# A three-stage vision block on one core: normalising on GpSimd, other places for the router's jobs, and the tokenizer's last projections in two banks

## The chip, the cores and the metric

The kernel runs on one core of a Trainium2 chip. The metric is the device time of one execution in microseconds. A core has TensorE (PE in the rows, PEld for its weight loads), VectorE (DVE), ScalarE (ACT), GpSimd (POOL) and SyncE (SP, which here only issues transfers). PE writes to eight PSUM banks of 128 x 512 float32.

## The reference, cut to what matters

The input is an image of 2 x 64 x 64 tokens of 256 channels. Three stages follow each other:

```python
# tokenizer: 8x8 windows, 8 heads, rotary positions
q, k, v = split(xw @ qkv_w.T + qkv_b)
out = softmax(rope(q) * scale @ rope(k).T) @ v
h = out @ proj_w.T + proj_b                       # 2 x 4096 x 256, a class token is put in front
# layer 0, first half: phasor memories, gated retrieval
h = h + attn_ref(layernorm(h))
# layer 0, second half: a routed MLP
x = layernorm(h)
weights = x @ wr + br                             # one number for each of the 4097 tokens
_, idx = top_k(weights, 2048)
sel = x[idx[:2047]]
y = (gelu(sel @ w1 + b1) @ w2 + b2) * weights[idx]
h = h + x + scatter(y)                            # at the chosen tokens
```

So for each of the two images the 2047 tokens of highest weight have to be found, their rows gathered, pushed through the MLP (256 to 1024 to 256) and scattered back onto a base that every token gets.

## The kernel before, in words

The program is a row of blocks. At the end of each, all five engines meet at a barrier: `tokenizer`, `encoders`, `phasors`, `retrieval`, `feed_forward`. Within a block each engine has its own list of instructions in program order, and semaphores tie the lists together.

**`tokenizer`** runs over 64 tiles of 128 tokens in software-pipelined steps `s`. One step works on tile s for the q, k and v products, on tile s-5 for the scores, s-7 and s-8 for the transposed probabilities and their product with v, and on tile s-12 for the projection (`PROJ = 12`, L294). Steps 64 to 76 only empty the pipeline. q and k products go to the banks `ps_z[0]` and `ps_z[1]` in turn; the projection goes to `ps_proj`, the right half of one bank. ScalarE copies it to `h` (L461, `h_copied`), GpSimd adds the bias row (L407), and the next projection waits for ScalarE's copy. Every fourth projection also waits for `out_copied`, the copy of the attention output of its group's last tile (L450).

**`retrieval`** runs over the same 64 tiles (32 for each image) in steps of PE products, DVE statistics, ACT copies and six small GpSimd instructions that make `kq` for the next tile. During the second image's steps (s = 32 to 67) the function `extra` weaves in the **router** of the first image, whose jobs are placed by step number: eight rounds of a radix search (`compare`, `count`, a sum over partitions on PE, `narrow`), then `ties`, `ranks` (PLACES = 58), `places`, three thirds of `rows` (from ROWS = 60), GpSimd's `route_marks`, and `spots` (SPOTS = 63), 33 small matmuls on PE whose sums become the indices `idx`. `rows` builds a one-hot bfloat16 table 33 columns by 128, eleven columns at a time, one `tensor_scalar` each (L1450). `route_marks` is two GpSimd multiplications in one step (L1503). After the indices GpSimd issues two groups of four indirect transfers (L1546), which gather rows for the first and the second unit of the MLP. GpSimd's part of a step comes before `extra` of that step in its list, and `kq` of the next step stands behind both.

**`feed_forward`** does 8 units of 512 gathered tokens, four units for each image. In unit u PE runs, for eight column blocks c, six matmuls of 128 x 512 (`product`, L88 to L90) into a ring of four banks; ACT applies gelu (L1809) and makes the high part (L1784), DVE the low part (`low_hid`, L1689). Then PE transposes the next unit's normalised rows (`turn`, L1849), and multiplies by w2 in four quarters of 24 matmuls of 128 x 256 each. DVE's `low_xt`, `weigh`, `statistics` and `combine` belong to that second half. In units 0 to 4 ACT also does one `add_base` (L1521) for each c. The normalised rows `f_xn` are written by DVE (`normalise`, L1662): for unit 0 at once, for unit u+1 one after each of the `low_hid` of c = 1 to 4. GpSimd gathers rows for unit u+2 and scatters results (L1620).

The second image's router runs inside units 0 to 2. Its job k stands in a table by unit and column block, on DVE in front of `low_hid` of the block before, on PE in front of the matmuls of that block; "half" is PE's third quarter of the second half:

```python
JOBS = {(0, 3): 0, (0, 5): 1, (0, 7): 2, (0, HALF_WAY): 3, (1, 1): 4, (1, 3): 5, (1, 5): 6,
        (1, 7): 7, (1, HALF_WAY): 8, (2, 1): 9, (2, 7): 10}
```

Jobs 0 to 7 are the search rounds. Their sums go to `ps_t0`, the bank that `turn` also writes, so `turn` waits until the jobs in front of it have been read (`sums_read`).

Unit 0 begins with statistics, `normalise`, `moments`, `low_xt`, `weigh`, then the router's `weights`, `keys`, `compare`, `count` on DVE, and only then the statistics of unit 1, from which ACT takes a square root before its first gelu.

Of the kernel before, what the change touches and what calls it, by code (L numbers as in the profile page):

```python
# [92 lines left out]
def tokenizer(nc, g, a):  # L93


    with ExitStack() as ctx:
# [53 lines left out]

        def steps(eng, step):
# [27 lines left out]
        with nc.Block() as block:  # L179
# [50 lines left out]
            def _(pe):  # L230
                def step(s, i):
# [56 lines left out]
                    if live(s, PROJ):  # L288
# [4 lines left out]
                        for k in range(KC):  # L293
                            t = nc.tensor.matmul(ps_proj, o_t[:, turn(m), k, at:at + P], wproj[:, k, :], start=(k == 0), stop=(k == KC - 1))  # L294
# [134 lines left out]
            def _(act):  # L429
# [7 lines left out]
                def step(s, i):  # L437
# [22 lines left out]
                    if live(s, PROJ):  # L460
                        nc.scalar.activation(h[:, bass.ds((s - PROJ) * DIM, DIM)], ps_proj, ACT.Copy).then_inc(h_copied, 1)  # L461
# [482 lines left out]
def retrieval(nc, g, a, out):  # L944
# [7 lines left out]
    with ExitStack() as ctx:  # L952
# [32 lines left out]
        TIES, PLACES = ROUND_FROM + 2 * ROUNDS + 1, ROUND_FROM + 2 * ROUNDS + 2  # L985
# [31 lines left out]
        with nc.Block() as block:  # L1017
# [32 lines left out]
            def _(pool):  # L1050
# [279 lines left out]
def route_vector(nc, dve, g, f, ps):  # L1330
# [16 lines left out]
    def moments():  # L1347
# [9 lines left out]
        if b == 0:  # L1357
            V.tensor_copy(g["iota_b"], place_c[:, C_IOTA:C_IOTA + P])
# [107 lines left out]
def route_tensor(nc, pe, g, f, ps):  # L1466
# [21 lines left out]
    def spots():  # L1488
        pe.wait_ge(f["marks_ready"], 1)
# [60 lines left out]
def feed_forward(nc, g, a, out):  # L1550


    with ExitStack() as ctx:
# [50 lines left out]
        with nc.Block() as block:  # L1604
# [470 lines left out]
```

## Time and profile before

| what | us |
|---|---|
| median of 3 runs (1095.82, 1101.23, 1101.39) | 1101.23 |
| the profiled execution | 1098.44 |
| its span | 1096.6 |
| PE busy | 999.3 (91%) |
| DVE busy | 753.2 (69%) |
| ACT busy | 623.7 (57%) |
| POOL busy | 486.3 (44%) |
| mean granted TensorE clock over the span | 0.962 |

The span lies 1.84 us inside the profiled execution's own time. Matmul records overlap, so PE's busy share says that something was in its pipe and not that it ran at its peak. By the trace the tokenizer lasts until about 320 us, the encoders until about 626, the phasors until about 640, retrieval until 858 and the MLP to the end.

### The profile page before, as it was taken

What the parts mean: (1) busy time and instruction counts of PE and PEld (TensorE: products, weight loads), DVE (VectorE), ACT (ScalarE), POOL (GpSimd) and SP (SyncE); (2) the same over time, 40 slices, a digit from 0 to 9 for tenths busy, and PEclk for the clock granted to TensorE, in tenths of its full rate; (3) what the DMA queues carried; (4) which work ended last, traced back from release to release, by engine and by line L of the source; (5) the groups of instructions that cost most, each with busy time, mean ns of one, the idle gap of its engine ahead of it and who ended that gap; (6) DMA issues with size and microseconds to landing.
All of it is one profiled execution on the core that took longest, in us unless ns stands there. A gap on an engine that the chain in (4) does not pass through costs nothing. (4 is left out here: it accounts for less than half of the span.)

```text
span 1096.6 us, 29634 instructions
## 1 busy us (share of the span) xinstructions
PE 999.3 (91%) x10661; PEld 872.4 (80%) x10661; DVE 753.2 (69%) x2174; ACT 623.7 (57%) x1571; POOL 486.3 (44%) x842
## 2 busy tenths in 40 slices
PE   6899999999859999999999669999997479899996
PEld 5678888888649999999999648888876378788885
DVE  5989999999726866666666626667877577754542
ACT  5767777777534445554455635556655266677552
POOL 4668888888762223222223024444564302333311
PEclk9999999999989999999999869999999689899998
DMA  7111001100000000000000001114212212222100
GB/s 210 33 30 32 29 29 33 29 29 13 2 1 1 1 0 0 0 0 0 0 0 1 1 12 39 39 57 140 73 40 89 84 50 78 68 77 83 44 30 19
DMA packets 44229, 41.02 MB, mean 37 GB/s; under 512 B 4949, under 2 KB 41465, under 8 KB 44153
## 3 DMA queue, kind: packets, MB, share of 16 engines
q1 hardware_dynamic: 41080, 31.63, 9.0%
q0 software_dynamic: 3072, 8.39, 2.4%
q8 instruction: 46, 0.75, 0.3%
q14 instruction: 31, 0.25, 0.1%
HBM read 19.04 MB, written 20.98 MB: 36 GB/s over the span
## 5 line engine op out<-in xcount | busy, mean ns | idle before, releaser
L744 ACT ACTIVATE hid<-bank,enc_b 128x256 f32<-128x256 f32 (+1 forms) x231 | 109.1, 472 | 59.4 <-PE bank L90 59.4
L88 PE MATMUL bank<-xn_t,enc_w 128*128 128x256 f32 (+1 forms) x462 | 133.2, 288 | 1.5 <-DVE xn_t L627 1.5
L90 PE MATMUL bank<-xn_t,enc_w 128*128 128x256 f32 (+1 forms) x462 | 129.4, 280 | 0.0
L89 PE MATMUL bank<-xn_t,enc_w 128*128 128x256 f32 (+1 forms) x462 | 129.4, 280 | 0.0
L414 POOL TENSOR_TENSOR V<-V 128x512 f32<-128x512 f32 x64 | 82.8, 1294 | 58.1 <-DVE V L335 53.6
L705 POOL TENSOR_TENSOR e_agg<-e_agg,eps 128x2 f32<-128x2 f32 (+1 forms) x33 | 9.1, 275 | 199.3 <-DVE e_agg L612 199.3
L1620 POOL DMA_INDIRECT out<-f_res,idx x32 | 32.2, 1006 | 144.0 <-DVE f_res L1698 139.1
L88 PEld LDWEIGHTS bank<-xn_t,enc_w 128*128 128x128 f32 x462 | 87.8, 190 | 7.4 <-issue 5.5
L457 ACT ACTIVATE V<-bank 64x128 f32<-64x128 f32 x256 | 69.3, 271 | 41.4 <-PE bank L294 35.6
L90 PEld LDWEIGHTS bank<-xn_t,enc_w 128*128 128x128 f32 x462 | 88.0, 191 | 0.0
L89 PEld LDWEIGHTS bank<-xn_t,enc_w 128*128 128x128 f32 x462 | 87.8, 190 | 0.0
L1689 DVE TENSOR_TENSOR ffn_hid<-f_hid,ffn_hid 128x512 fp32r<-128x512 f32 x64 | 43.9, 690 | 45.9 <-ACT ffn_hid L1784 45.7
L1809 ACT ACTIVATE f_hid<-bank,th 128x512 f32<-128x512 f32 x64 | 43.9, 686 | 54.7 <-PE bank L90 54.7
L627 DVE TENSOR_TENSOR xn_t<-bank,xn_t 128x512 fp32r<-128x512 f32 (+1 forms) x33 | 22.6, 685 | 76.2 <-ACT xn_t L730 76.2
L88 PE MATMUL bank<-ffn_hl,ffn_hid 128*128 128x256 f32 x256 | 72.7, 284 | 0.3
L89 PE MATMUL bank<-ffn_hl,ffn_hid 128*128 128x256 f32 x256 | 72.4, 283 | 0.0
L90 PE MATMUL bank<-ffn_hl,ffn_hid 128*128 128x256 f32 x256 | 72.4, 283 | 0.0
L1158 PE MATMUL bank<-wout,y_t 128*128 128x257 f32 x260 | 69.8, 391 | 2.4 <-DVE tok_w L1241 1.2
L1071 POOL TENSOR_TENSOR kq<-trig,gg 128x40 f32<-128x40 f32 (+1 forms) x65 | 17.0, 261 | 121.3 <-PE bank L1133 106.2
L294 PE MATMUL bank<-V 128*128 128x256 f32 x256 | 66.7, 383 | 2.8 <-ACT h L461 1.9
L400 POOL TENSOR_TENSOR V<-V,sinv 128x512 f32<-128x512 f32 x64 | 66.9, 1046 | 4.7 <-DVE sinv L341 4.7
L446 ACT ACTIVATE V<-V 128x512 f32<-128x512 f32 x64 | 40.5, 632 | 44.6 <-DVE V L318 44.6
(324 smaller groups left out, 3308.6 us busy)
## 6 DMA issues: line engine op xcount, KB each, us to landing
V<-in_x_t SPq DMA_DIRECT2D x64, 128.0 KB, 2.2
rows<-h SPq DMA_DIRECT2D x16, 512.0 KB, 2.8
out<-h SPq DMA_DIRECT2D x16, 512.0 KB, 2.9
ffn_raw<-in_ffn_w SPq DMA_DIRECT2D x2, 1024.0 KB, 7.9
th<-in_enc_w SPq DMA_DIRECT2D x1, 896.0 KB, 6.1
V<-in_qkv_w SPq DMA_DIRECT2D x3, 256.0 KB, 3.6
r_h<-rows,idx POOLq DMA_INDIRECT x32, 2.9
out<-f_res,idx POOLq DMA_INDIRECT x32, 2.4
```

Source lines behind the costliest of these rows:

```text
L88: nc.tensor.matmul(out, lhs[HI], rhs[HI], start=start, stop=False)
L89: nc.tensor.matmul(out, lhs[HI], rhs[LO], start=False, stop=False)
L90: return nc.tensor.matmul(out, lhs[LO], rhs[HI], start=False, stop=stop)
L294: t = nc.tensor.matmul(ps_proj, o_t[:, turn(m), k, at:at + P], wproj[:, k, :], start=(k == 0), stop=(k == KC - 1))
L400: nc.gpsimd.tensor_tensor(rows, rows, sinv[:, :].unsqueeze(2).to_broadcast([P, HEADS, WTOK]), ALU.mult).then_inc(p_ready, 1)
L414: nc.gpsimd.tensor_tensor(qk_t[:, turn(i), j], rope_c[:, m], rope_s[:, m], ALU.add).then_inc(rope_added, 1)
L446: nc.scalar.activation(probs[:, m % 2], probs[:, m % 2], ACT.Exp, scale=SCALE).then_inc(exp_done, 1)
L457: t = nc.scalar.activation(v_half[c * WTOK:(c + 1) * WTOK, i % VBUF, w, :], ps_v[w * WTOK:(w + 1) * WTOK, c * P:(c + 1) * P], ACT.Copy)
L744: nc.scalar.activation(hid[:, c, 0:n], ring[c % RING][:, 0:n], ACT.Gelu, bias=b1[:, c:c + 1]).then_inc(gelu_done, 1)
L1158: x = nc.tensor.matmul(ps_w[:, 0:DIM + 1], y_t[:, m, k, :], wout[:, k, :], start=(k == 0), stop=(k == KC - 1))
L1689: nc.vector.tensor_tensor(hid_hl[:, LO, c, :], hid[:, c % RING, :], high(hid_hl[:, HI, c, :]), ALU.subtract).then_inc(hid_split, 1)
L1809: nc.scalar.activation(hid[:, c % RING, :], ring[c % RING][:, :], ACT.Gelu_apprx_tanh, bias=b1[:, c:c + 1]).then_inc(gelu_done, 1)
```

## The change

It has several parts. Nothing is left out of the computation.

1. Tokenizer: the twelve projections of steps 64 to 75 go to `ps_z[0]` and `ps_z[1]` in turn, and each waits for the ScalarE copy of the one before the last.
2. Retrieval: `ranks` and all that follows move one step later; `rows` is one `tensor_tensor` of 128 x 1408 for each third; the two `route_marks` stand in two steps; the first unit's gather follows the indices and the second unit's gather goes to the start of `feed_forward`.
3. MLP: GpSimd normalises units 1 to 7; DVE keeps unit 0. The factors of the base are made right after the reciprocal. In unit 0 the statistics of unit 1 come before `weigh` and the router's work. The router's jobs stand at other places, with a new place "late" (PE's fourth quarter).

```diff
+        def proj_of(s):
+
+            return ps_z[s % 2][:, 0:DIM] if isinstance(s, int) and s >= LAST else ps_proj
...
-                        after(pe, h_copied, s - PROJ)
+                        if isinstance(s, int) and s >= LAST:
+                            after(pe, z_moved, LAST)
+                            after(pe, rope_done, LAST)
+                        after(pe, h_copied, s - PROJ - (isinstance(s, int) and s > LAST))
...
-        TIES, PLACES = ROUND_FROM + 2 * ROUNDS + 1, ROUND_FROM + 2 * ROUNDS + 2
+        TIES, PLACES = ROUND_FROM + 2 * ROUNDS + 1, ROUND_FROM + 2 * ROUNDS + 3
...
-                    if s == ROWS:
-                        route_marks(nc, pool, g, f)
-                    if s == SPOTS:
+                    if ROWS < s <= ROWS + 2:
+                        route_marks(nc, pool, g, f, s - ROWS - 1)
+                    if s == SPOTS + 1:
                         gather(nc, pool, g, f, g["f_h"], 0)
-                    if s == SPOTS + 2:
-                        gather(nc, pool, g, f, g["f_h"], 1)
...
-        for c in range(part * third, (part + 1) * third):
-            n = V.tensor_scalar(at_row[:, c, :], g["iota_b"], f["row_of"][:, c:c + 1], None, ALU.is_equal)
-        n.then_inc(f["rows_ready"], 1)
+        at = slice(part * third, (part + 1) * third)
+        V.tensor_tensor(at_row[:, at, :], f["row_of"][:, at].unsqueeze(2).to_broadcast([P, third, P]),
+                        place_c[:, C_IOTA:C_IOTA + P].unsqueeze(1).to_broadcast([P, third, P]), ALU.is_equal).then_inc(f["rows_ready"], 1)
...
-        JOBS = {(0, 3): 0, (0, 5): 1, (0, 7): 2, (0, HALF_WAY): 3, (1, 1): 4, (1, 3): 5, (1, 5): 6, (1, 7): 7, (1, HALF_WAY): 8, (2, 1): 9, (2, 7): 10}
+        JOBS = {(0, 4): 0, (0, 7): 1, (0, HALF_WAY): 2, (0, LATE): 3, (1, 1): 4, (1, 4): 5, (1, 7): 6, (1, HALF_WAY): 7, (1, LATE): 8, (2, 1): 9, (2, 7): 10}
...
+                def normalise(u, m):
+
+                    pool.wait_ge(rstd_ready, u + 1)
+                    pool.wait_ge(xt_ready, u)
+                    pool.wait_ge(sw_ready, u)
+                    for i in range(UNIT):
+                        n = nc.gpsimd.tensor_scalar(xn[:, i, :], hc[:, m, i, :], ln_agg[:, i, 0:1], ln_rstd[:, i:i + 1], ALU.subtract, ALU.mult)
+                    n.then_inc(xn_ready, 1)
...
+                gather(nc, pool, g, g["route"][0], hc, 1)
                 for u in range(UNITS):
+                    if u + 1 < UNITS:
+                        normalise(u + 1, 1 - u % 2)
                     if u == 2:
-                        route_marks(nc, pool, g, f)
+                        for e in range(2):
+                            route_marks(nc, pool, g, f, e)
...
-                        for i in range(UNIT):
-                            normalise(0, 0, i)
+                        normalise_first()
+                        base_factors(0)
                         find["moments"]()
                         low_xt(0)
+                        statistics(1, 1)
+                        dve.wait_ge(raw_ready, 2)
+                        dve.wait_ge(xn_ready, 1)
+                        aggregate(1)
                         weigh(0, 0)
...
                         find["count"](0)
-                        statistics(1, 1)
-                        dve.wait_ge(raw_ready, 2)
-                        aggregate(1)
...
                             if c == 0:
                                 scale(u + 1)
-                            elif c <= UNIT:
-                                normalise(u + 1, 1 - m, c - 1)
+                                base_factors(u + 1)
...
                     route((u, HALF_WAY))
+                    route((u, LATE))
                     combine(u, m, 1)
```

Two places show how the lists change. First GpSimd's list from retrieval's last `kq` work to the first scatter of the MLP. Before:

```order
L1082 TENSOR_TENSOR ffn_hl<-ffn_raw,ffn_hl 128x256 [waits ffn_high]
L1546 DMA r_h<-rows,idx 128x256 [waits rows_stored0,spots_ready0]
L1546 DMA r_h<-rows,idx 128x256 x7
L1017 UNCONDITIONAL_BRANCH
L1612 UNCONDITIONAL_BRANCH [waits barrier_Pool_Activation_PE_DVE_SP_gather]
L1546 DMA r_h<-rows,idx 128x256 [waits f_xn_ready,f_base_done]
L1546 DMA r_h<-rows,idx 128x256 x3
L1620 DMA out<-f_res,idx 8194x256 [waits f_res_ready,base_stored0]
```

With the change:

```order
L1089 TENSOR_TENSOR ffn_hl<-ffn_raw,ffn_hl 128x256 [waits ffn_high]
L1505 TENSOR_TENSOR r_found<-r_in_tile,th 128x33x16 [waits tiles_ready0]
L1547 DMA r_h<-rows,idx 128x256 [waits rows_stored0,spots_ready0]
L1547 DMA r_h<-rows,idx 128x256 x3
L1024 UNCONDITIONAL_BRANCH
L1613 UNCONDITIONAL_BRANCH [waits barrier_Pool_Activation_PE_DVE_SP_gather]
L1547 DMA r_h<-rows,idx 128x256 x4
L1623 TENSOR_SCALAR f_xn<-r_h,f_agg,f_rstd 128x256 [waits f_sw_ready,f_xt_ready,f_rstd_ready]
L1623 TENSOR_SCALAR f_xn<-r_h,f_agg,f_rstd 128x256 x3
L1547 DMA r_h<-rows,idx 128x256 [waits f_xn_ready,f_base_done]
L1547 DMA r_h<-rows,idx 128x256 x3
L1630 DMA out<-f_res,idx 8194x256 [waits f_res_ready,base_stored0]
```

Four of the eight gathers in front of the barrier now stand behind it, the second mark stands right in front of the first gather, and four normalising instructions stand between the gathers of unit 1 and unit 2.

Second, DVE's list in unit 0 from `low_xt` on. Before:

```order
L1684 TENSOR_TENSOR f_xn_t<-bank,f_xn_t 128x512
L1676 SCALAR_TENSOR_TENSOR bias_wide,f_sw<-f_xn,th 128x256 [waits f_xn_ready]
L1676 SCALAR_TENSOR_TENSOR bias_wide,f_sw<-f_xn,th 128x256
L1676 SCALAR_TENSOR_TENSOR bias_wide,f_sw<-f_xn,th 128x256 [waits f_sums_done] x2
L1679 TENSOR_SCALAR f_sw<-f_sw,th 128x4 [waits f_sums_done]
L1363 RECIPROCAL th<-th 128x33 [waits std_ready1]
```

With the change:

```order
L1700 TENSOR_TENSOR f_xn_t<-bank,f_xn_t 128x512
L1659 BN_STATS f_raw<-r_h 128x6 [waits gathered1]
L1659 BN_STATS f_raw<-r_h 128x6 x3
L1664 BN_AGGR f_agg<-f_raw 128x2 [waits f_xn_ready,f_raw_ready]
L1664 BN_AGGR f_agg<-f_raw 128x2 x3
L1692 SCALAR_TENSOR_TENSOR bias_wide,f_sw<-f_xn,th 128x256 [waits f_xn_ready]
L1695 TENSOR_SCALAR f_sw<-f_sw,th 128x4 [waits f_sums_done]
L1366 RECIPROCAL th<-th 128x33 [waits std_ready1]
```

The eight statistics instructions of unit 1 come ahead of `weigh` and of all router work of the unit, and they wait for the gather that GpSimd now issues behind the barrier.

## Rows read from the trace of the kernel before

**Rows 1.** Stretches: from:to, length, busy us of PE, PEld, DVE, ACT, POOL, PEclk, DMA
```profile
829.10:833.66 4.56, 4.56 (x16) 3.75 (x17) 1.89 (x7) 2.11 (x7) 2.49 (x8) 0.63 0.00 0
...
866.26:890.92 24.66, 17.34 (x54) 13.03 (x55) 17.80 (x68) 14.45 (x27) 4.70 (x4) 0.77 0.14 44
890.92:918.89 27.97, 25.86 (x166) 22.69 (x167) 21.66 (x66) 18.49 (x33) 8.47 (x8) 1.00 0.23 76
918.89:951.67 32.78, 27.73 (x200) 24.83 (x201) 23.74 (x95) 18.42 (x33) 7.67 (x7) 0.91 0.14 49
1026.20:1050.25 24.05, 24.05 (x159) 21.78 (x157) 13.23 (x39) 15.46 (x25) 3.99 (x4) 1.00 0.06 22
```

**Rows 2.** Timeline at the tokenizer's end: start, us, what, [idle before <-releaser]
```profile
285.76 1.02 PE L294 MATMUL bank<-V 128*128 128x256 f32 x4
...
286.62 0.60 PE L247 MATMUL bank<-const,V 128*128 128x128 f32 x4
...
311.39 0.45 ACT L450 ACTIVATE V<-bank 128x128 f32<-128x128 f32 x2
...
318.06 1.10 PE L294 MATMUL bank<-V 128*128 128x256 f32 x4 [0.57 <-ACT h L461]
...
319.66 0.72 POOL L407 TENSOR_TENSOR h<-h,wide_proj 128x256 f32<-128x256 f32 x1 [0.94 <-ACT h L461]
```

**Rows 3.** Timeline of PE, POOL and DVE at retrieval's end
```profile
818.61 0.41 PE L1472 MATMUL bank<-th,const 128*128 128x33 f32 x2 [1.17 <-DVE th L1426]
829.10 0.33 PE L1117 MATMUL bank<-const,kq 128*128 128x128 f32 x1 [2.65 <-POOL kq L1077]
...
825.79 2.13 POOL L1503 TENSOR_TENSOR r_found<-r_in_tile,th 128x528 bf16<-128x528 f32 x2 [2.50 <-DVE r_in_tile L1443]
845.11 1.29 POOL L1546 DMA_INDIRECT r_h<-rows,idx  x1 [8.26 <-DVE idx L1461]
854.52 1.00 POOL L1546 DMA_INDIRECT r_h<-rows,idx  x1 [0.30 <-issue]
...
839.03 1.87 DVE L1450 TENSOR_SCALAR r_at_row<-th 128x128 bf16<-128x128 bf16 x11
852.84 0.42 DVE L1252 BATCH_NORM_STATS2 raw<-h 128x6 f32<-128x256 f32 x1
857.97 1.40 DVE L1645 BATCH_NORM_STATS2 f_raw<-r_h 128x6 f32<-128x256 f32 x4 [4.71 <-PEq L1017]
```

**Rows 4.** The page's transfer issues: the gathers, us from issue to landing
```profile
r_h<-rows,idx POOLq DMA_INDIRECT x32, 2.9
```

**Rows 5.** Timeline of ACT, PE and DVE in unit 0
```profile
860.36 1.38 DVE L1662 TENSOR_SCALAR f_xn<-r_h,f_agg,f_rstd 128x256 f32<-128x256 f32 x4
...
864.92 1.29 DVE L1684 TENSOR_TENSOR f_xn_t<-bank,f_xn_t 128x512 fp32r<-128x512 f32 x2 [2.01 <-ACT f_xn_t L1779]
...
873.14 0.30 ACT L1773 ACTIVATE f_std<-f_agg,eps 128x4 f32<-128x4 f32 x1 [6.18 <-DVE f_agg L1650]
...
882.00 0.61 PE L1477 MATMUL bank<-th,const 128*128 128x15 f32 x2 [4.85 <-DVE th L1393]
...
884.57 0.17 DVE L1398 SCALAR_TENSOR_TENSOR th<-bank,th 128x15 f32<-128x15 f32 x1
...
885.79 0.67 DVE L1393 TENSOR_REDUCE th<-f_in_tile 128x15 f32<-128x495 f32 x1
```

**Rows 6.** Timeline of POOL, DVE and PE in unit 2
```profile
937.33 3.03 POOL L1503 TENSOR_TENSOR f_found<-f_in_tile,th 128x528 bf16<-128x528 f32 x2 [1.17 <-DVE f_in_tile L1443]
...
939.32 1.18 DVE L1662 TENSOR_SCALAR f_xn<-r_h,f_agg,f_rstd 128x256 f32<-128x256 f32 x1
...
947.89 1.04 PE L1492 MATMUL bank<-f_found,f_at_row 128*128 128x32 bf16 x33 [5.04 <-DVE f_at_row L1450]
```

**Rows 7.** GpSimd's groups by form: count, busy us, mean ns
```profile
L407 POOL TENSOR_TENSOR h<-h,wide_proj 128x256 f32 x40 | 29.3, 732 | 0.0
...
L715 POOL TENSOR_TENSOR rpos<-posn,minus_half 128x32 f32<-128x32 f32 x1 | 5.4, 5434 | 0.0
```

More of the change, by code:

```diff
@@ L293, in step @@
                         for k in range(KC):
-                            t = nc.tensor.matmul(ps_proj, o_t[:, turn(m), k, at:at + P], wproj[:, k, :], start=(k == 0), stop=(k == KC - 1))
+                            t = nc.tensor.matmul(proj_of(s), o_t[:, turn(m), k, at:at + P], wproj[:, k, :], start=(k == 0), stop=(k == KC - 1))
                     if live(s, 0) or live(s, PROJ):
@@ L1585, in feed_forward @@
         exists = lambda u: not isinstance(u, int) or u < UNITS
-        HALF_WAY = "half"
-        JOBS = {(0, 3): 0, (0, 5): 1, (0, 7): 2, (0, HALF_WAY): 3, (1, 1): 4, (1, 3): 5, (1, 5): 6, (1, 7): 7, (1, HALF_WAY): 8, (2, 1): 9, (2, 7): 10}
+        HALF_WAY, LATE = "half", "late"
+        JOBS = {(0, 4): 0, (0, 7): 1, (0, HALF_WAY): 2, (0, LATE): 3, (1, 1): 4, (1, 4): 5, (1, 7): 6, (1, HALF_WAY): 7, (1, LATE): 8, (2, 1): 9, (2, 7): 10}
         def jobs_until(u):
-            return sum(at[0] < u or at[0] == u and at[1] != HALF_WAY for at in JOBS)
+            return sum(at[0] < u or at[0] == u and at[1] not in (HALF_WAY, LATE) for at in JOBS)
         def order(eng, unit):
@@ L1655, in scale, with normalise_first, base_factors @@
                     nc.vector.reciprocal(ln_rstd[:, :], ln_std[:, :]).then_inc(rstd_ready, 1)
-                def normalise(u, m, i):
-                    if i == 0:
-                        dve.wait_ge(rstd_ready, u + 1)
-                        after(dve, xt_ready, u)
-                    n = nc.vector.tensor_scalar(xn[:, i, :], hc[:, m, i, :], ln_agg[:, i, 0:1], ln_rstd[:, i:i + 1], ALU.subtract, ALU.mult)
-                    if i == UNIT - 1:
-                        n.then_inc(xn_ready, 1)
-                        after(dve, base_done, u)
-                        nc.vector.scalar_tensor_tensor(out=base_shift[:, :], in0=ln_agg[:, :, 0], scalar=-1.0, in1=ln_rstd[:, :],
-                                                       op0=ALU.mult, op1=ALU.mult)
-                        nc.vector.tensor_scalar(base_scale[:, :], ln_rstd[:, :], 1.0, None, ALU.add).then_inc(base_ready, 1)
+                def normalise_first():
+                    dve.wait_ge(rstd_ready, 1)
+                    for i in range(UNIT):
+                        n = nc.vector.tensor_scalar(xn[:, i, :], hc[:, 0, i, :], ln_agg[:, i, 0:1], ln_rstd[:, i:i + 1], ALU.subtract, ALU.mult)
+                    n.then_inc(xn_ready, 1)
+                def base_factors(u):
+                    dve.wait_ge(rstd_ready, u + 1)
+                    after(dve, base_done, u)
+                    nc.vector.scalar_tensor_tensor(out=base_shift[:, :], in0=ln_agg[:, :, 0], scalar=-1.0, in1=ln_rstd[:, :],
+                                                   op0=ALU.mult, op1=ALU.mult)
+                    nc.vector.tensor_scalar(base_scale[:, :], ln_rstd[:, :], 1.0, None, ALU.add).then_inc(base_ready, 1)
                 def weigh(u, m):
@@ L1868, in unit @@
                         for i in range(2):
[L1869 to L1871 removed]
+                            if c == 1 and exists(u + 1):
+                                if i == 0:
+                                    pe.wait_ge(xt_split, u + 2)
+                                route((u, (HALF_WAY, LATE)[i]))
                             i0 = (2 * c + i) * P
```

18 lines of the change are left out of this document (5 added, 13 removed).

## The prediction, made before the changed kernel ran

> **What bounds the kernel now.** I read the busy time by stretches first [rows 1]. A late unit of the MLP takes 24.05 us with PE never idle and a granted clock of 1.00: there PE's own work is the bound. Units 0 to 2 take 24.66 (from the first matmul to the next `turn`), 27.97 and 32.78, with PE idle for 2 to 7 us in each and a clock of 0.77 in unit 0 and 0.91 in unit 2. The column part of a unit at full clock is about 11.3 us (half of 24.05 less the turn), so unit 0 loses some 13 us, unit 1 about 3 to 4, unit 2 about 8. Who ends the waits is in the timelines: DVE, each time. The second place is retrieval's end [rows 3], where PE waits for DVE's `ties`, for GpSimd's marks and for DVE's `rows`, and where GpSimd's gathers end the stage. The third is the tokenizer's end [rows 2], where each projection waits for ScalarE's copy of the last. Everything else (tokenizer body, encoders, retrieval body, units 3 to 7) is not touched in a way that reaches the end of a stage.
>
> **Tokenizer's end.** Projections of steps 72 to 75 follow each other 1.66 us apart: 1.10 of matmul and 0.57 of waiting for the copy [rows 2]. With two banks PE goes on at once; the same four matmuls took 0.86 from start to next start where PE never waited (285.76 to 286.62 [rows 2]). Step 72 still waits for the attention copy L450 that ends at 311.84, and for PE, which is free at about 312.1. So step 75 starts at 312.1 + 3 x 0.87 = 314.7 in place of 318.06, and GpSimd's last addition, 2.3 later, ends at 317.05 in place of 320.38: **-3.3** (bounds -2.5 and -4). The added waits on `z_moved` and `rope_done` stand at step 64, where ScalarE's copies of v hold PE anyway: nothing.
>
> **Retrieval's end and the hand-over.** Eight gathers run from 845.11 to 855.52, about 1.3 each, and DVE starts the MLP at 857.97, 2.45 after the last [rows 3]. DVE's own last instruction ends at 853.26. Four gathers fewer end GpSimd at 850.3, so this alone gives 855.52 - 853.26 = 2.3. The rest is in the steps before:
> - `ranks` a step later: PE's wait of 1.17 and about as much of its own order go: -1.
> - Marks one at a time, 1.07 each (half of 2.13), each behind a `kq` that is made already: PE's wait of 2.65 at 829.10 goes. The stretch behind it ran at a clock of 0.63 and took 4.56 us [rows 1] where a step takes 2.8: -1.7 more.
> - `rows` as one instruction. The trace has no such instruction. Upper bound: 1408 elements at the price of L1393, 0.67 us for 495 [rows 5], 1.9 us; lower, an estimate: 1.4, the same with a quarter of 0.67 as fixed. Eleven small ones took 1.87 undisturbed [rows 3]. I take 1.55: -0.3 for each third, of which two show.
> - Against that: DVE now has `rows` in three steps of PE's last busy stretch, some 3.3 us of DVE in a step of 2.8: +1.5. And one long instruction takes the place of eleven gaps in which GpSimd's `kq` could slip in: +1.3 in one step.
>
> Step by step this puts the last step's work about 5 us earlier, the first gather at about 842.2, GpSimd's end at 847.5, DVE's at 848. The MLP starts 2.45 later: 850.4 for 857.97. I take **-7.2** (bounds -4, should the lists lock as below, and -8.5).
>
> **Unit 0.** Today ACT gets the statistics of unit 1 at 873.14, 15.2 us after the block's start, after 6.18 idle; its first gelu comes behind that, PE runs out of banks, waits 4.85 for the first sum at 882.00 [rows 5] and comes back cold. Now the statistics (1.4 + 0.4) stand right behind `low_xt`, which ends 8.2 after the start (866.2 [rows 5]). Their rows must have landed: GpSimd issues four gathers at 0, 1.6, 2.9 and 4.2, landing takes 2.9 [rows 4], so 7.1: hidden by 1 us. ACT is free at 10, its first gelu at 11.6, just behind PE's first block. From then DVE is the chain: from 8.2 to today's release of `turn` it is busy 17.8 of 24.66 [rows 1]. Off come four `f_xn` (1.4 [rows 5]) and one whole round (884.57 to 886.46, 1.9 [rows 5]), since only jobs 0 and 1 stand before `turn`, and most of the 6.9 idle, as ACT no longer starts late. I get `turn` at 24.3 after the start for 32.95: -8.6. GpSimd's four instructions and DVE's are in each other's way (below): +1. **-7.6** (bounds -4, with a cold clock once more, and -9).
>
> **GpSimd's normalising.** No row shows a one-input GpSimd instruction of this size. Nearest: an addition of 128 x 256, 732 ns [rows 7]. I take 0.5 (bounds 0.3 and 0.75). Four are 2 us, due from column block 1 until `turn`, 7 us later: hidden. Behind them in GpSimd's list stand the gather for unit u+2 (needed 15 us later) and the scatter: hidden too. The work it takes from DVE is hidden in units 3 to 7 today, so nothing there.
>
> **Units 1 and 2.** In unit 1 the jobs stand three blocks apart, so PE's wait for a round goes; but `turn` waits for the job in front of block 7, and DVE reaches it only behind ACT's seventh gelu: **-0.9** (bounds 0 and -2). In unit 2 PE waits 5.04 for `rows` [rows 6]. DVE loses three `f_xn` (1), 0.8 by which one was stretched, 3 x 0.3: 2.5 us earlier. But GpSimd's four instructions now come before the two marks: +1.7. **-0.8** (bounds +1.5 and -4).
>
> Sum: -3.3 - 7.2 - 7.6 - 0.9 - 0.8 = **-19.8**, against the profiled execution's 1098.44: 1078.6. That execution lies 2.8 below the median of three (1101.23). I put the forecast half-way, at **1080**.
>
> **A rule that speaks against it.** In unit 2 two marks took 3.03 us and DVE's `f_xn` 1.18 beside them [rows 6], where the marks alone took 2.13 [rows 3]: each waited for the other, some 0.45 and 0.8 us at a time. The Trainium skill, "SBUF — State Buffer", section "Who interferes with whom", says that DVE and GpSimd share one port pair, held for a whole instruction, and that a DVE instruction with two SBUF inputs contends with a GpSimd one that reads SBUF. By that rule the new `rows`, every `low_hid` and each of GpSimd's instructions shut each other out, which is the first rival below; the trace agrees for the one pair that it shows.
>
> **The rivals.**
> - *Shut out in full.* If each of GpSimd's instructions costs DVE 0.8 us where DVE is the chain: four in unit 0 (3.2, of which 1 is in the sum), four plus two in unit 2 (4.8, 1.7 in the sum), two in unit 1 (1.6), and in retrieval 1.3 for each third (4, 1.3 in the sum). That is 9.6 more: **1089**. For it: rows 6. Against: GpSimd's additions and DVE's instructions lie side by side through the tokenizer, and GpSimd has pauses. 0.17.
> - *The clock stays up.* PE's waits in units 0 and 2 get so short that the granted clock stays at 2.4 GHz: unit 2's block 7 and turn cost 2.5 less, retrieval 1, the rounds fit: **1074**. For it: a wait of 1.17 was followed by no slow matmul, one of 2.65 was [rows 3]. Against: I expect waits of 2 to 4 us. 0.15.
> - *GpSimd is slow at it (slower than before).* GpSimd spends 5434 ns on 128 x 32 elements in one group [rows 7]. If a `tensor_scalar` with two column operands ran on such a path, the four would have to fit the 7 us before `turn`: 1.8 each. Above that every one of seven units is late by four times the excess; at 2.5 us each the gain is gone, at 3.5 it ends at 1080 + 48 = **1128**. Against: that group is a power, this is a subtraction and a multiplication. 0.04.
> - *The change doesn't reach the end* (banks not freed in turn, the barrier later for another reason): 1096 to 1101. 0.03.
>
> **How the numbers follow.** My own case has 0.61, its range 1074 to 1087. With the rivals on both sides the range is **1071 to 1091**; outside lie the slow GpSimd, the unchanged time and the tails. A measurement can tell about 0.5% (5.5 us) from no change: faster by more 0.93, within 0.03, slower 0.04.
>
> **What would show it.** In the changed profile: projections 0.87 apart at the tokenizer's end and its last GpSimd addition at 317; no wait of PE for GpSimd's `kq` over 1.5 us; four gathers before the barrier and the MLP's first statistics near 847 on the new clock of the span (850.4 - 3.3); `turn` of unit 1 about 24 us later; GpSimd's `f_xn` near 0.5 us; unit 1 near 27, unit 2 near 32, the later units unchanged at 24 to 25. I am wrong if DVE's `low_hid` or `rows` stretch beyond 1 and 2 us, if DVE waits for the gather in front of unit 1's statistics, or if `turn` waits for `f_xn`.

## The result, and the profile after

The changed kernel takes **1082.99 us** (median of 4 runs, 1080.63 to 1085.39), the one before 1099.95 on the same chip (4 runs, 1095.82 to 1101.39): ratio 0.9852, 95% interval 0.9815 to 0.9889. The profiled execution took 1081.95 (span 1080.2) for 1098.44 (span 1096.6), so 16.4 us of span have to be found.

The page after, busy time and the granted clock in 40 slices:

```profile
PE 994.9 (92%) x10661; PEld 870.3 (81%) x10661; DVE 743.3 (69%) x2085; ACT 624.2 (58%) x1571; POOL 534.1 (49%) x870
...
PEclk9999999999989999999999859999999799899998
```

The stretches of the MLP after. Columns: from:to, length, busy us (count) of PE, PEld, DVE, ACT, POOL, granted clock, DMA share, GB/s. They are unit 0 from its first matmul to `turn`, unit 1, unit 2 and a late unit, as in [rows 1]:

```profile
855.05:872.16 17.11, 14.97 (x52) 11.41 (x53) 15.33 (x59) 14.96 (x28) 8.68 (x7) 0.82 0.13 41
872.16:899.27 27.11, 25.64 (x167) 22.83 (x167) 20.84 (x62) 18.32 (x33) 13.36 (x13) 1.00 0.24 78
899.27:934.29 35.02, 27.80 (x202) 24.86 (x203) 22.84 (x66) 17.95 (x32) 19.21 (x13) 0.88 0.18 57
1009.26:1033.31 24.05, 24.05 (x157) 21.78 (x156) 12.14 (x34) 15.46 (x26) 12.50 (x12) 1.00 0.15 45
```

Unit 0 is 7.5 shorter (24.66 before), unit 1 0.9 (27.97), the late unit is the same. **Unit 2 is longer**: 35.02, for 32.6 from `turn` to `turn` before, and its clock is lower (0.88 for 0.91 in [rows 1]). Its timeline shows why (start, us, engine, line, what, [idle before <-what ended it]); first GpSimd and DVE, then PE:

```profile
918.64 9.89 POOL L1623 TENSOR_SCALAR f_xn<-r_h,f_agg,f_rstd 128x256 f32<-128x256 f32 x4 [1.87 <-DVE f_rstd L1669]
...
919.93 1.62 DVE L1453 TENSOR_TENSOR f_at_row<-th 128x1408 bf16<-128x1408 f32 x1
...
922.07 1.82 DVE L1453 TENSOR_TENSOR f_at_row<-th 128x1408 bf16<-128x1408 f32 x1
...
924.41 1.61 DVE L1453 TENSOR_TENSOR f_at_row<-th 128x1408 bf16<-128x1408 f32 x1
...
928.50 2.13 POOL L1505 TENSOR_TENSOR f_found<-f_in_tile,th 128x528 bf16<-128x528 f32 x2
...
930.68 1.06 PE L1495 MATMUL bank<-f_found,f_at_row 128*128 128x32 bf16 x33 [7.22 <-POOL f_found L1505]
931.58 0.77 PE L88 MATMUL bank<-f_xn_t,ffn_hl 128*128 128x512 f32 x1
932.15 0.63 PE L89 MATMUL bank<-f_xn_t,ffn_hl 128*128 128x512 f32 x1
```

DVE has all of `rows` ready at 926.02. The marks come at 930.63, because GpSimd's four `f_xn` stand ahead of them and take 9.89 us. PE waits 7.22 where it waited 5.04 [rows 6], and the matmuls behind the wait start at a slow pace (0.63 us each for a 128 x 512 product, 0.39 to 0.40 in full stride). The group of `f_xn` by form (count, busy us, mean ns, idle before) shows that the instruction is dear elsewhere too, 1531 ns on average:

```profile
L1623 POOL TENSOR_SCALAR f_xn<-r_h,f_agg,f_rstd 128x256 f32<-128x256 f32 x28 | 42.7, 1531 | 19.4 <-DVE f_rstd L1669 19.4
```

The tokenizer's end, and the encoders' first activation (PE, GpSimd, ScalarE):

```profile
310.37 4.58 PE L301 MATMUL bank<-V 128*128 128x256 f32 x20
...
312.00 4.18 POOL L414 TENSOR_TENSOR h<-h,wide_proj 128x256 f32<-128x256 f32 x5 [0.72 <-ACT h L468]
...
310.56 0.45 ACT L457 ACTIVATE V<-bank 128x128 f32<-128x128 f32 x2
...
316.49 0.42 ACT L754 ACTIVATE bias_ffn<-wide_ffn 128x256 fp32r<-128x256 f32 x1 [1.12 <-PEq L183]
```

Twenty matmuls stand back to back, GpSimd's additions are level with them and end at 316.18. From the last attention copy (it ends at 311.01; before at 311.84 [rows 2]) to the first activation of the encoders it is 5.48, for 8.85 before.

Retrieval's end (PE; GpSimd; DVE):

```profile
829.21 0.33 PE L1122 MATMUL bank<-const,kq 128*128 128x128 f32 x1 [1.20 <-POOL kq L1084]
...
835.03 0.98 PE L1495 MATMUL bank<-r_found,r_at_row 128*128 128x32 bf16 x33 [0.83 <-DVE r_at_row L1453]
...
825.55 1.08 POOL L1505 TENSOR_TENSOR r_found<-r_in_tile,th 128x528 bf16<-128x528 f32 x1
826.60 1.63 POOL L1078 TENSOR_TENSOR kq<-trig,gg 128x40 f32<-128x40 f32 x1
...
829.80 2.52 POOL L1505 TENSOR_TENSOR r_found<-r_in_tile,th 128x528 bf16<-128x528 f32 x1
...
839.09 1.29 POOL L1547 DMA_INDIRECT r_h<-rows,idx  x1 [6.76 <-DVE idx L1464]
...
825.84 2.27 DVE L1453 TENSOR_TENSOR r_at_row<-th 128x1408 bf16<-128x1408 f32 x1
...
829.77 1.61 DVE L1453 TENSOR_TENSOR r_at_row<-th 128x1408 bf16<-128x1408 f32 x1
...
846.75 1.41 DVE L1659 BATCH_NORM_STATS2 f_raw<-r_h 128x6 f32<-128x256 f32 x4 [2.37 <-PEq L1024]
```

PE's wait for `kq` is 1.20 for 2.65 [rows 3], and the granted clock of the stretch behind it (829.21 to 833.00) is 1.00. The MLP starts 530.26 behind the encoders' first activation, for 537.28 before (320.69 to 857.97).

In unit 0 (ACT; PE) `deviation` and `turn` read now:

```profile
856.75 0.30 ACT L1790 ACTIVATE f_std<-f_agg,eps 128x4 f32<-128x4 f32 x1 [1.01 <-DVE f_agg L1664]
...
868.38 0.40 PE L1480 MATMUL bank<-th,const 128*128 128x15 f32 x2 [0.25 <-DVE th L1396]
872.16 1.07 PE L1866 MATMUL bank<-const,f_xn 128*128 128x128 f32 x8 [1.89 <-DVE th L1404]
```

**The ledger.** The tokenizer up to its last attention copy (L457, L450 before) does the same work in every kernel of this study, and yet that copy ended anywhere from 310.76 to 314.79 in fourteen profiled executions. No run shows why. So stages are compared from that copy on, each by the starts of its first instruction and of the next stage's (the program's end is taken from spans rounded to 0.1):

| stage, us | before | after | difference |
|---|---|---|---|
| tokenizer, last attention copy to the encoders | 8.85 | 5.48 | -3.37 |
| encoders to the MLP's first statistics | 537.28 | 530.26 | -7.02 |
| unit 0, `turn` (0) to `turn` (1) | 29.12 | 21.58 | -7.54 |
| unit 1 | 27.97 | 27.11 | -0.86 |
| unit 2 | 32.58 | 35.02 | +2.44 |
| units 3 to 6 | 98.62 | 99.02 | +0.40 |
| `turn` (7) to the end | 46.51 | 46.89 | +0.38 |
| from the last attention copy to the end | 784.76 | 769.19 | -15.57 |

The other 0.83 of the span's difference is the tokenizer before that copy, and lies within its spread of 4. The other stages repeat better, each in one profiled execution of each kernel. Of the kernels below that leave retrieval alone, encoders to MLP took 529.8 to 531.5 (nine with the changed one, mean 530.5), and unit 2 left alone took 34.97 to 35.02 in seven. Units 0 and 1 together took 48.0 to 49.4 where neither was touched, mostly as 21.5 + 27.1 or as 20.8 + 28.6, and units 3 to 6 took 98.0 to 99.0 together in every kernel below but the last, whose unit 3 waits for unit 2's order. A difference inside such a spread shows nothing.

### The profile page after: what moved, and what is told of

Same layout as the page of the kernel before. It is cut to its first block and busy times, and to the rows that moved or that the text cites. A ratio compares the mean times of both kernels' runs of the same rounds, so it can differ in the third digit from the quotient of the medians.

```text
span 1080.2 us, 29595 instructions
## 1 busy us (share of the span) xinstructions
PE 994.9 (92%) x10661; PEld 870.3 (81%) x10661; DVE 743.3 (69%) x2085; ACT 624.2 (58%) x1571; POOL 534.1 (49%) x870
```

## The experiments

Theory: the stages gained as forecast, and unit 2 lost because the marks stand behind a slow `f_xn` in GpSimd's list. Rivals: `f_xn` decides wherever the marks stand; or DVE's new `rows` is the trouble. All edits are made to the changed kernel, one at a time. Ratios are to the kernel before, run in the same batch.

**Marks ahead of `f_xn`**

```diff
+                    if u == 2:
+                        for e in range(2):
+                            route_marks(nc, pool, g, f, e)
                     if u + 1 < UNITS:
                         normalise(u + 1, 1 - u % 2)
-                    if u == 2:
-                        for e in range(2):
-                            route_marks(nc, pool, g, f, e)
```

> Only the order in GpSimd's list in unit 2 is changed: the two marks ahead of the four f_xn of unit 3. Theory 1 (the marks were late because they stood behind 9.89 us of f_xn): marks done by about 922, PE's wait in front of the 33 spot matmuls ends with DVE's last rows near 926.0 and falls from 7.2 to about 3; the f_xn of unit 3 then end near 931, so turn of unit 3 comes some 3 us earlier: unit 2 (turn to turn) 35.0 -> 32, the kernel 3 us shorter than the changed one. Rival (the f_xn decide, wherever the marks stand): turn waits for f_xn instead, unit 2 stays at 35 and the time is the same.

1079.71 (1078.48 to 1080.51), ratio 0.9824 (0.9811 to 0.9838). Unit 2 took 31.47. Its GpSimd, PE and DVE:

```profile
920.43 2.51 POOL L1505 TENSOR_TENSOR f_found<-f_in_tile,th 128x528 bf16<-128x528 f32 x2 [1.16 <-DVE f_in_tile L1446]
922.94 10.27 POOL L1623 TENSOR_SCALAR f_xn<-r_h,f_agg,f_rstd 128x256 f32<-128x256 f32 x4
...
929.66 1.04 PE L1495 MATMUL bank<-f_found,f_at_row 128*128 128x32 bf16 x33 [3.69 <-DVE f_at_row L1453]
```

The marks are done at 922.94, PE's wait is halved and is DVE's again. Unit 2 is 3.55 shorter; the theory stands. `turn` of unit 3 starts at 933.26, 0.05 behind the last `f_xn`, which ends at 933.21. PE's own matmuls run until 933.13, though, so `f_xn` holds `turn` up by 0.1 at most.

**`f_xn` back on DVE in every unit**

```diff
-                        normalise(u + 1, 1 - u % 2)
+                        if not ((u + 1) > 0):
+                            normalise(u + 1, 1 - u % 2)
...
                                 base_factors(u + 1)
+                            if (u + 1) > 0 and 1 <= c <= UNIT:
+                                normalise_part(u + 1, 1 - m, c - 1)
```

> The four f_xn of every unit go back to DVE, one behind each of column blocks 1 to 4; all else is the changed kernel. Theory 1 (units 0 and 1 gained from the early statistics and the thinner list of rounds, only little from f_xn, and unit 2 lost by f_xn on GpSimd): unit 0 gets 1.6 longer (4 x 0.41), unit 1 0 to 1, unit 2 3 shorter, units 3 to 7 unchanged: about the same as the changed kernel (1082, or 1 less). Rival (the move to GpSimd carried unit 0's gain): unit 0 is 4 us or more longer, and the kernel is near 1085.

1083.18, ratio 0.9852 (0.9838 to 0.9866). Unit 0 took 22.00 (+0.42), unit 1 27.13, unit 2 32.20 (-2.8), units 3 to 6 98.20 (-0.8). From the last attention copy to the end it is 766.91, 2.3 less than the changed kernel. The medians (1083.18 and 1082.99) show none of this; in the profiled execution the tokenizer was the slowest of all (314.79), what it was in the other four isn't recorded. Of the differences only unit 2's is clear of the spreads above: units 0 and 1 together took 49.13, inside theirs, and units 3 to 6 lie inside theirs too. So the move that gives the change its name carried **none** of the gain on balance: it is worth about half a microsecond in unit 0 (22.00, where the kernels with units 0 and 1 untouched took 20.7 to 21.6) and costs 2.8 in unit 2.

**`rows` as eleven small instructions**

```diff
-        V.tensor_tensor(at_row[:, at, :], f["row_of"][:, at].unsqueeze(2).to_broadcast([P, third, P]),
-                        place_c[:, C_IOTA:C_IOTA + P].unsqueeze(1).to_broadcast([P, third, P]), ALU.is_equal).then_inc(f["rows_ready"], 1)
+        for c in range(part * third, (part + 1) * third):
+            n = V.tensor_scalar(at_row[:, c, :], g["iota_b"], f["row_of"][:, c:c + 1], None, ALU.is_equal)
+        n.then_inc(f["rows_ready"], 1)
...
```

With it comes back, once, the bfloat16 copy of the column numbers that the small instructions read.

> Only rows go back to eleven small DVE instructions for each third. Theory 1 (a long DVE instruction with two SBUF inputs keeps GpSimd out for its whole length): the kq of 1.63 and the mark of 2.52 in retrieval fall to 0.25 and 1.1, the four f_xn in unit 2 from 9.89 to about 6.5 us, PE's wait for the marks from 7.2 to about 4.5; DVE pays 0.3 a third more. Net 1 to 3 us shorter than the changed kernel. Rival (GpSimd's f_xn is slow by itself, and DVE is not in its way): the f_xn in unit 2 stay near 9.9 and the time is 1 us longer.

1085.08, ratio 0.9866 (0.9848 to 0.9884). The first half of the theory holds, its sum doesn't. The same places in the trace (DVE and GpSimd in retrieval, then in unit 2):

```profile
828.93 4.03 DVE L1455 TENSOR_SCALAR r_at_row<-th 128x128 bf16<-128x128 bf16 x11
...
834.62 1.87 DVE L1455 TENSOR_SCALAR r_at_row<-th 128x128 bf16<-128x128 bf16 x11
...
828.64 1.08 POOL L1507 TENSOR_TENSOR r_found<-r_in_tile,th 128x528 bf16<-128x528 f32 x1
829.69 0.25 POOL L1078 TENSOR_TENSOR kq<-trig,gg 128x40 f32<-128x40 f32 x1
...
929.14 3.85 DVE L1455 TENSOR_SCALAR f_at_row<-th 128x128 bf16<-128x128 bf16 x11
...
925.04 5.29 POOL L1625 TENSOR_SCALAR f_xn<-r_h,f_agg,f_rstd 128x256 f32<-128x256 f32 x4 [1.87 <-DVE f_rstd L1671]
```

GpSimd is free: `kq` 0.25 for 1.63, four `f_xn` 5.29 for 9.89. Now DVE pays: eleven small ones take 4.03 and 3.85 where GpSimd works beside them, 1.87 where it doesn't. The MLP starts 534.10 behind the encoders (3.6 more), unit 2 is 33.44 (1.6 less) with PE waiting 5.67, for `rows`. The long instruction is the better one in retrieval, though each kind costs someone the overlap.

**One bank for the last projections**

```diff
-            return ps_z[s % 2][:, 0:DIM] if isinstance(s, int) and s >= LAST else ps_proj
+            return ps_proj
...
-                        if isinstance(s, int) and s >= LAST:
-                            after(pe, z_moved, LAST)
-                            after(pe, rope_done, LAST)
-                        after(pe, h_copied, s - PROJ - (isinstance(s, int) and s > LAST))
+                        after(pe, h_copied, s - PROJ)
```

> Only the tokenizer's last projections go back to one bank. Theory 1 (the bank is worth 3.3 us, and 0.9 of the 4.2 by which the encoder starts earlier came from elsewhere in the tokenizer): the encoder's first activation moves from 316.49 to 319.8, projections again 1.66 apart, the kernel 3.3 longer. Rival (all 4.2 are the banks'): 320.7 and 4.2 longer.

1088.14, ratio 0.9904 (0.9889 to 0.9920). ScalarE's copies are 1.66 apart again, and from the last attention copy to the encoders it is 8.86 for 5.48: **3.38**. The rest of the 4.2 was the tokenizer's own start.

**All eight gathers in retrieval**

```diff
                     if s == SPOTS + 1:
                         gather(nc, pool, g, f, g["f_h"], 0)
+                    if s == SPOTS + 2:
+                        gather(nc, pool, g, f, g["f_h"], 1)
...
-                gather(nc, pool, g, g["route"][0], hc, 1)
```

> Only the four gathers of unit 1's rows go back to the end of retrieval. Theory 1 (in the changed kernel GpSimd's fourth gather ends at 844.31 and DVE's last instruction at 844.38, so the two are level, and each gather put back, 1.3 us, shows in full): the MLP's start 5.3 us later against the encoder's start, unit 0 unchanged, the kernel 5 longer. Rival (the prediction's own figure: the gathers alone are worth 2.3, because DVE ends later anyway): 2 to 3 longer.

1088.40, ratio 0.9906 (0.9890 to 0.9921). GpSimd issues until 850.36, DVE has been done since 845.25:

```profile
844.83 0.42 DVE L1259 BATCH_NORM_STATS2 raw<-h 128x6 f32<-128x256 f32 x1
852.80 1.41 DVE L1660 BATCH_NORM_STATS2 f_raw<-r_h 128x6 f32<-128x256 f32 x4 [7.56 <-PEq L1024]
```

Encoders to MLP 535.19, 4.7 over the mean. In the changed kernel the four gathers are worth 4.7, and the prediction's 2.3 is too little.

**Both marks in one step of retrieval**, in two places; the diff is of the first kernel, the second has `if s == ROWS + 1`:

```diff
-                    if ROWS < s <= ROWS + 2:
-                        route_marks(nc, pool, g, f, s - ROWS - 1)
+                    if s == ROWS:
+                        for e in range(2):
+                            route_marks(nc, pool, g, f, e)
```

> Only retrieval's two marks are made in one step again, two steps later than the places as in the changed kernel's first mark. Theory 1 (two marks in a row hold up kq): PE's wait for kq rises from 1.20 to about 2.3, a stretch of slow clock behind it, the MLP's start 1 to 2.5 us later. Rival (what holds kq now is rows as one long instruction on DVE, not the marks): the start moves by less than 0.5.

1087.65, ratio 0.9899 (0.9881 to 0.9917). This kernel put the marks a step ahead of the changed kernel's first one, so the words "as in the changed kernel's first mark" are wrong, and it moved two things. GpSimd and PE:

```profile
827.54 2.13 POOL L1506 TENSOR_TENSOR r_found<-r_in_tile,th 128x528 bf16<-128x528 f32 x2 [3.19 <-DVE r_in_tile L1447]
829.63 1.64 POOL L1078 TENSOR_TENSOR kq<-trig,gg 128x40 f32<-128x40 f32 x1
...
832.24 0.47 PE L1123 MATMUL bank<-const,kq 128*128 128x128 f32 x1 [4.04 <-POOL kq L1084]
```

Encoders to MLP 535.78, 5.3 over the mean: both expectations were too low. So the second kernel:

> Both marks of retrieval in one step again, but in the step in which the changed kernel makes the first. The earlier trial put them together one step sooner, where GpSimd stood 3.19 us waiting for r_in_tile and PE then 4.04 for kq; it moved two things. Theory 1 (the step matters, the splitting little): PE's wait for kq near 2.3, the MLP's start 1 us later than in the changed kernel (encoder to MLP about 532). Rival (splitting is what matters): the start 4 to 5 us later, as in the earlier trial (535.8).

1087.27, ratio 0.9900 (0.9883 to 0.9917); encoders to MLP 533.60, 3.1 over the mean, PE's wait for `kq` 3.71. Two marks in a row took 3.51 beside a `rows` of 2.27, and the next `rows` of 1.92 caught a copy of `kq` (1.67 for 0.20). It lies between the two expectations: of the 5.3, splitting is worth some 3.1, the later step some 2.2, each read off one trace of a stage whose unchanged times differ by up to 1.7.

**Unit 1's statistics late again**

```diff
                         low_xt(0)
-                        statistics(1, 1)
-                        dve.wait_ge(raw_ready, 2)
-                        dve.wait_ge(xn_ready, 1)
-                        aggregate(1)
                         weigh(0, 0)
...
                         find["count"](0)
+                        statistics(1, 1)
+                        dve.wait_ge(raw_ready, 2)
+                        dve.wait_ge(xn_ready, 1)
+                        aggregate(1)
```

> Only unit 1's statistics and their aggregation go back behind the first count in DVE's list of unit 0. Theory 1 (they carried most of unit 0's gain, by letting ScalarE start its gelus): ScalarE's deviation moves from 856.75 to about 862, turn (0) to turn (1) from 21.6 to 25.5 or more. Rival (the thinner list of rounds carried it): unit 0 gets less than 2 us longer.

1087.76, ratio 0.9900 (0.9885 to 0.9915). Unit 0 25.23, unit 1 28.24 (48.69 together before this edit, 53.47 with it: +4.8, or 4.1 to 5.4 against the spread of the unchanged). The theory stands, though unit 0 alone got 3.65 longer, a little less than it asked for. ACT idles 6.01 in front of `deviation`, as it did before the change (6.18 [rows 5]), and PE waits for the sum at `L1480` again:

```profile
864.18 0.30 ACT L1790 ACTIVATE f_std<-f_agg,eps 128x4 f32<-128x4 f32 x1 [6.01 <-DVE f_agg L1664]
...
874.47 0.61 PE L1480 MATMUL bank<-th,const 128*128 128x15 f32 x2 [3.47 <-DVE th L1396]
```

**Unit 0's rounds in their old places**

```diff
-        JOBS = {(0, 4): 0, (0, 7): 1, (0, HALF_WAY): 2, (0, LATE): 3, (1, 1): 4, (1, 4): 5, (1, 7): 6, (1, HALF_WAY): 7, (1, LATE): 8, (2, 1): 9, (2, 7): 10}
+        JOBS = {(0, 3): 0, (0, 5): 1, (0, 7): 2, (0, HALF_WAY): 3, (1, 1): 4, (1, 4): 5, (1, 7): 6, (1, HALF_WAY): 7, (1, LATE): 8, (2, 1): 9, (2, 7): 10}
```

> Only unit 0's jobs go back to column blocks 3, 5 and 7 and half-way (three rounds ahead of turn in place of two). Theory 1 (one round is worth its own DVE time, 1.9 us): unit 0 gets 2 us longer, later units the same. Rival (a round in front of every second block makes PE wait so long that its clock falls again): 4 us or more, with a granted clock under 0.8 in unit 0.

1083.22, ratio 0.9853 (0.9834 to 0.9872). Unit 0 22.29, unit 1 26.71: 49.0 together for 48.7. Both theories are wrong. A third round ahead of `turn` costs unit 0 0.7, since PE now waits three times, 0.27, 1.27 and 0.73, and 0.64 in front of `turn` in place of 1.89; unit 1 has most of it back, and the granted clock from `turn` to `turn` (0.80, in the changed kernel 0.75) doesn't fall. The 0.3 over both units is inside their spread, so no price of a round is shown.

**Half of GpSimd's `f_xn`.** The multiplication by `f_rstd` is left out in units 1 to 7.

```diff
-                        n = nc.gpsimd.tensor_scalar(xn[:, i, :], hc[:, m, i, :], ln_agg[:, i, 0:1], ln_rstd[:, i:i + 1], ALU.subtract, ALU.mult)
+                        n = nc.gpsimd.tensor_scalar(xn[:, i, :], hc[:, m, i, :], ln_agg[:, i, 0:1], None, ALU.subtract)
```

> GpSimd's f_xn without its second operation: the multiplication by f_rstd is left out in units 1 to 7, the subtraction of the mean stays. It prices the instruction. The fastest of the 28 took 1.22 us with both operations, an addition of two tiles of the same size 0.73. Theory 1 (the price is one per operation): the fastest is 0.6 to 0.8. Rival (the price is that of the form with a column as operand, however many operations): 1.2 again.

One run, 1082.94. The tile's instructions on GpSimd (ns: fastest, median, slowest), here and in the changed kernel:

```profile
L1623 POOL TENSOR_SCALAR f_xn<-r_h,f_agg x28: 915/1027/2712, 865.5 to 1031.6; 128x256 f32<-128x256 f32 x28
```

```profile
L1623 POOL TENSOR_SCALAR f_xn<-r_h,f_agg,f_rstd x28: 1216/1274/3881, 862.7 to 1030.9; 128x256 f32<-128x256 f32 x28
```

Neither theory: the second operation is 0.30 of 1.22, and what is left, 0.92, is still above an addition of two such tiles (729 ns after, 732 before [rows 7]). In unit 2 the four took 8.31, and the unit 33.87.

**Towards a better unit 2.** Marks first, and unit 3's `f_xn` alone back on DVE:

```diff
                     if u + 1 < UNITS:
-                        normalise(u + 1, 1 - u % 2)
+                        if not ((u + 1) == 3):
+                            normalise(u + 1, 1 - u % 2)
...
+                            if (u + 1) == 3 and 1 <= c <= UNIT:
+                                normalise_part(u + 1, 1 - m, c - 1)
```

(The moved marks, as in the first experiment, are left out of this cut.)

> The marks of unit 2 first in GpSimd's list, and unit 3's four f_xn alone back on DVE (behind column blocks 1 to 4); GpSimd keeps those of the other units. With the marks first alone, turn of unit 3 started at 933.26, 0.05 behind the end of GpSimd's four f_xn, which took 10.27 us beside rows. Theory 1 (GpSimd's f_xn is what turn waits for there): DVE's rows end some 1.2 later for the f_xn, PE's spots with them, and turn follows at once: unit 2 31.5 -> 31 or a little less, the time that of the marks-first kernel or 0.5 less. Rival (DVE is so full in unit 2 that everything moves to it in full): unit 2 33, 1.5 longer.

1079.70 (1077.49 to 1082.98), ratio 0.9831 (0.9809 to 0.9854). Unit 2 32.23: PE waits 4.46 for `rows`, since three `f_xn` now stand between them. That is 0.8 more than with the marks alone; neither expectation is met (31 and 33), and the time can't be told from that kernel's.

Then, on top of it, three steps moved:

```diff
-        JOBS = {(0, 4): 0, (0, 7): 1, (0, HALF_WAY): 2, (0, LATE): 3, (1, 1): 4, (1, 4): 5, (1, 7): 6, (1, HALF_WAY): 7, (1, LATE): 8, (2, 1): 9, (2, 7): 10}
+        JOBS = {(0, 4): 0, (0, 7): 1, (0, HALF_WAY): 2, (0, LATE): 3, (1, 1): 4, (1, 4): 5, (1, 7): 6, (1, HALF_WAY): 7, (1, LATE): 8, (2, 1): 9, (2, 8): 10}
...
-                        if u == 2 and 2 <= c < 5:
-                            find["rows"](c - 2)
+                        if u == 2 and 1 <= c < 4:
+                            find["rows"](c - 1)
...
-                            if (u + 1) == 3 and 1 <= c <= UNIT:
-                                normalise_part(u + 1, 1 - m, c - 1)
+                            if u + 1 == 3 and c == UNIT:
+                                for i in range(UNIT):
+                                    normalise_part(u + 1, 1 - m, i)
...
+                    route((u, FC))
                     if exists(u + 1):
                         turn(u + 1)
```

> As the kernel with unit 3's f_xn on DVE, and three steps of unit 2 in another place: rows behind column blocks 0, 1 and 2 (one earlier), the four f_xn together behind block 4, and PE's spots behind column block 7 in place of ahead of it. Theory 1 (PE's wait for rows can be covered by its own block 7): rows ready 1.3 us earlier, PE's wait from 3.7 to under 2, block 7 off the chain: unit 2 near 29, 2 us or more below the marks-first kernel (1077 to 1078). Rival (low_hid behind rows holds up ScalarE's ring and so PE's blocks 5 to 7): unit 2 stays at 31 or more.

1080.46 (1078.39 to 1082.66), ratio 0.9840 (0.9822 to 0.9858). PE's rows:

```profile
925.43 0.98 PE L1495 MATMUL bank<-f_found,f_at_row 128*128 128x32 bf16 x33 [1.49 <-DVE f_at_row L1453]
...
929.63 1.94 PE L1879 MATMUL bank<-const,f_xn 128*128 128x128 f32 x8 [3.22 <-DVE th L1462]
```

The wait for `rows` falls to 1.49 as expected, and comes back as 3.22 in front of `turn`: it must not overwrite the sums before DVE has read them, and DVE does four `f_xn` and four `low_hid` first. Unit 2 31.27, unit 3 26.16 for 24.76. The rival's number, by another mechanism.

The best by time are thus the marks-first kernel and the two built on it, 1079.7 to 1080.5, which this study can't tell apart. From the last attention copy to the end the marks-first kernel took about 2.5 less than the changed one (766.62 for 769.19). The two intervals of the ratios overlap, so its gain over the changed kernel rests on the trace, above all on unit 2's 3.55, and isn't shown by the times alone.

## Why the prediction came out as it did

- **Total.** 1080 forecast, 1082.99 measured, inside the range. Term by term: tokenizer -3.3, measured -3.37; retrieval and hand-over -7.2, -7.02; unit 0 -7.6, -7.54; unit 1 -0.9, -0.86; unit 2 -0.8, **+2.44**. Summed, the terms miss by 3.3, and nearly all of that is unit 2, the step that failed. That the other terms agree to 0.2 is in part luck, as the next points say.
- **The failed step** is "I take 0.5" for GpSimd's `f_xn`, with the +1.7 for the two marks that come behind it. It takes 1.22 at its fastest, above the bound of 0.75, and four took 9.89 beside `rows`, so unit 2 got 2.44 longer where 0.8 less was forecast; with the marks ahead of it it was 31.47. The nearest row was an addition of two tiles of that size, 0.73, and I went below it because this one reads one tile only; the run with one operation (0.92) shows that the form itself is dearer. "Hidden" was right for units 3 to 7 within 0.8 us and wrong in unit 2, where I had named the marks as queued behind it but priced them by 0.5.
- **Retrieval was right in sum, not in its parts.** The items listed there add to -5.5 (-2.3, -1, -2.65, -1.7 and -0.6, against +1.5 and +1.3) and not to the -7.2 that was taken from a walk through the steps, of which nothing is shown. The four gathers are worth 4.7 and not 2.3: the figure came from DVE's end in the kernel before, which the other edits moved forward by more. `rows` as one instruction was booked as a small gain against 2.8 of harm; undone alone it costs 3.6. Its own price was right (1.61 for 1.55), and so was the held-up `kq` (+1.4 for +1.3), but I had set against it the eleven small ones undisturbed (1.87), where beside GpSimd's marks they take 4. Marks: 5.3 when undone with their step. The single effects (13.6 in all) overlap and don't add to 7. `ranks` a step later was never undone alone, so its -1 stays open.
- **Unit 0**: right in size. The early statistics carry 4.8 of it with unit 1, as argued. A round ahead of `turn` was booked at 1.9 and shows as 0.7 in unit 0 and 0.3 over both units, inside their spread; `f_xn` off DVE was booked at 1.4 and shows as 0.4. So that the sum came out at -7.54 for -7.6 is in part luck. The remaining 2 to 3 us come only with edits taken together (the trace before has PE cold behind a wait of 4.85 [rows 5], the one after none over 1.89); no run here splits them.
- **The clock** stayed a follower of the waits, as the case took it: 0.88 in unit 2 behind 7.22, 1.00 behind 1.20 in retrieval. "The clock stays up" was refuted in unit 2.
- **"Shut out in full"** had the right mechanism for `rows` and the marks, and mostly the wrong payer. DVE's `low_hid` is 695 ns on average after, and never over 0.88, so DVE isn't slowed in general; what it did was hold up GpSimd. Of the checks that I named, `low_hid` over 1 us didn't fire and `rows` over 2 us did, once: the first third in retrieval took 2.27, behind a mark. Unit 2, where the time was lost, had neither. And the pair that I named as agreeing with the rule was one of GpSimd's marks and DVE's `f_xn`, which reads one tile; the first pairs with two-input instructions are those of the new traces.
- **"GpSimd is slow at it"** was given 0.04, with 1.8 us each as the point from which it decides. In unit 2 the mean was 2.47: over the point, in one unit of seven. The other six had room.

## What to carry to other kernels

Work that is moved to an idle engine goes into that engine's list: price what stands behind it there, at the price it has beside the other engine's longest instruction, not alone. Here two marks ahead of four `f_xn` shortened their unit by 3.5 us, and `f_xn` itself, moved back whole, shortened it by 2.8. When a change makes several edits at one stage, undo each alone before crediting any: the edit in the headline may be the one that carries nothing. And compare stage by stage from a common event behind any part that varies by itself; here the first stage alone varied by 4 us, more than the effects of 2 to 3 us that were sought.

## What the runs showed of the hardware

- GpSimd's `tensor_scalar` with two column operands on 128 x 256 float32 took 1.22 us at its fastest and 1.27 in the median, with one operation 0.92 and 1.03, DVE's 0.41; GpSimd's addition of two tiles of that size 0.73.
- Beside three `rows` of 1.62, 1.82 and 1.61 (5.05 in sum) the four `f_xn` took 9.89: four times 1.22 and those three, 9.93. One of them took 3.88. The sum is what it would take if GpSimd stood still for all of each `rows`. By itself, with nothing on DVE, an `f_xn` took 1.22 (the last of unit 2 in the marks-first kernel), so 1.22 is its own price.
- It goes the other way too. With the marks on GpSimd, a `low_hid` took 1.59 for 0.68 (in the marks-first kernel), eleven small `rows` 4.03 for 1.87, and a long `rows` 2.52 for 1.61 (in the kernel with three steps moved).
- The Trainium skill, "SBUF — State Buffer", section "Who interferes with whom", says that whichever of the two engines issues first has the shared pair of ports for the whole instruction, and that the order of issue decides who blocks. In retrieval the traces agree, in both directions: a mark that began 0.29 ahead of a `rows` took its usual 1.08 and the `rows` 2.27 for 1.61; a mark that began 0.03 behind the next `rows` took 2.52, and that `rows` 1.61.
- Beside `f_xn` they don't agree throughout. A `low_hid`, also an instruction with two tiles read from SBUF, lay wholly inside an `f_xn`, and neither took longer than by itself (GpSimd, then DVE, in the changed kernel):

```profile
1003.19 1.22 POOL L1623 TENSOR_SCALAR f_xn<-r_h,f_agg,f_rstd 128x256 f32<-128x256 f32 x1 [1.41 <-DVE f_rstd L1669]
...
1003.70 0.69 DVE L1705 TENSOR_TENSOR ffn_hid<-f_hid,ffn_hid 128x512 fp32r<-128x512 f32 x1 [0.32 <-ACT ffn_hid L1801]
```

An `f_xn` that began while a `low_hid` ran took up to 1.6. For this pair the measurement decides: being shut out can't be priced as the whole of the other instruction.
